# Keeping all experts' weights in SBUF for a stage of routed feed-forward tiles, instead of loading one expert's weights from DRAM per tile

**Profiler page.** How to read it: one execution, slowest core, us unless ns; L and a number is a source line. 1 busy time by engine, 2 the same in 40 slices (tenths; PEclk the granted TensorE clock), 3 DMA queues, 4 the chain that set the end, 5 groups by cost and what they waited for, 6 DMA issues and landing times.

```text
span 2649.1 us, 60031 instructions
## 1 busy us (share of the span) xinstructions
PE 2375.5 (90%) x18363; PEld 1325.4 (50%) x18363; DVE 1810.4 (68%) x7946; ACT 1688.1 (64%) x2796; POOL 1780.6 (67%) x2141
## 2 busy tenths in 40 slices
PE   2899999999989878999999999988999999999888
PEld 1344444444448764544444545444444444444687
DVE  4788888888833247767667767767888888887222
ACT  2477777777755435555556555646777777777544
POOL 7679898989546554444445445556889898884565
PEclk9999999999989889999999999999999999999899
DMA  2343433434227684665655646423344343432576
GB/s 78 89 100 94 100 97 89 104 78 107 66 98 243 210 199 98 131 121 110 130 120 118 132 100 133 109 53 79 81 97 93 89 105 79 109 83 54 176 241 194
DMA packets 232049, 303.81 MB, mean 115 GB/s; under 512 B 26020, under 2 KB 194410, under 8 KB 222512
## 3 DMA queue, kind: packets, MB, share of 16 engines
q1 hardware_dynamic: 218752, 269.58, 43.4%
q0 software_dynamic: 12544, 29.47, 3.3%
q10 hardware_dynamic: 432, 0.92, 0.1%
HBM read 216.16 MB, written 86.86 MB: 114 GB/s over the span
## 4 chain that ended last, share of the span: by engine, by line
PE 58%; issue 10%; DVE 9%; ACT 6%; DMA 6%; SPq 5%; POOL 4%; DVEq 0%; POOLq 0%; ACTq 0%
PE ps_pv L1266 13%; PE ps_max L1244 12%; PE ps_scores L1226 10%; DVE masked L1522 6%; PE ps_mix L1139 5%; PE ps_mix L1145 4%; DMA qstack<-mT 4%; PE ps_scores L1324 4%; PE ps_scores L1314 4%; PE ps_scores L1229 3%; ACT probs L907 3%; PE ps_mix L1135 3%; SPq L543 2%; SPq L528 1%; ACT rot L932 1%
## 5 line engine op out<-in xcount | busy, mean ns | idle before, releaser
L1522 DVE CUSTOM_DVE_ANT_0 masked<-ps_max,con 128x512 bf16<-128x512 f32 (+3 forms) x3072 | 1394.8, 487 | 471.9 <-PE ps_max L1244 447.6
L907 ACT ACTIVATE probs<-ps_scores 128x1024 f32<-128x1024 f32 x960 | 972.0, 1019 | 409.0 <-PE ps_scores L1229 237.4
L1244 PE MATMUL ps_max<-kstack,qstack 112*128 112x512 bf16 (+3 forms) x3072 | 770.6, 306 | 76.0 <-DVE mx L1522 69.3
L699 POOL TENSOR_SCALAR_AFFINE_SELECT probs<-probs 128x512 f32<-128x512 f32 x768 | 477.8, 637 | 407.4 <-ACT probs L907 405.6
L1226 PE MATMUL ps_scores<-qstack,kstack 113*128 113x512 bf16 (+3 forms) x3072 | 672.4, 301 | 59.1 <-ACT probs L907 42.5
L1266 PE MATMUL ps_pv<-probs,vones 128*18 128x512 f32 (+3 forms) x6144 | 530.8, 441 | 11.3 <-POOL probs L699 11.3
L1244 PEld LDWEIGHTS ps_max<-kstack,qstack 112*128 112x128 bf16 x3072 | 259.0, 99 | 540.4 <-DVE mx L1522 394.7
L1226 PEld LDWEIGHTS ps_scores<-qstack,kstack 113*128 113x128 bf16 x3072 | 280.6, 98 | 211.6 <-ACT probs L907 43.5
L1229 PE MATMUL ps_scores<-qrope,krope 128*128 128x512 bf16 (+3 forms) x1024 | 271.7, 300 | 0.0
L1522 DVE DVE_READ_ACCUMULATOR2_ANT mx<- 128x1 f32 x3072 | 252.9, 82 | 0.0
L1266 PEld LDWEIGHTS ps_pv<-probs,vones 128*18 128x18 f32 x6144 | 123.5, 97 | 240.3 <-issue 199.6
(11 more groups left out here) (156 smaller groups left out, 3013.1 us busy)
## 6 DMA issues: line engine op xcount, KB each, us to landing
probs<-wexp_dram SPq DMA_DIRECT2D x76, 578.0 KB, 4.9
kstack<-k_dram SPq DMA_DIRECT2D x576, 64.0 KB
tok<-sorted_dram SPq DMA_DIRECT2D x76, 257.0 KB
q_dram<-qparts SPq DMA_DIRECT2D x48, 384.0 KB, 2.7
k_dram<-kparts SPq DMA_DIRECT2D x48, 384.0 KB, 2.6
qstack<-q_dram SPq DMA_DIRECT2D x96, 192.0 KB
qstack<-r_dram SPq DMA_DIRECT2D x64, 256.0 KB
kstack<-r_dram SPq DMA_DIRECT2D x64, 256.0 KB
```

Source lines behind the costliest of these rows:

```text
L699: last = pool.affine_select(out=v, in_=v, compare_op=ALU.is_ge, fill=0.0, base=0, pattern=[[0, 4], [1, P]], channel_multiplier=-1)
L907: act.activation(probs[quad % 2][:, piece, :], ps_scores[c % 2][:, :], ACT.Exp, scale=s["scale"])\
L1244: last = pe.matmul(ps[:, k * width:(k + 1) * width], qstack[par][0:s["krows"], h + k, i * P:(i + 1) * P], kstack[par][0:s["krows"], h + k, ...
L1522: last = dve.tensor_tensor_reduce(masked[n % 2][:, k * width:(k + 1) * width], ps_max[n % 2][:, k * width:(k + 1) * width], const("mask")[ ...
```

**Old kernel.**

- time, median of 3: 2645.27 us (2642.64 to 2650.47)
- the profiled execution: 2650.8 us, span 2649.1 us
- busy: PE, DVE, ACT, POOL: 2375.5, 1810.4, 1688.1, 1780.6 us
- weights, DRAM to SBUF (`probs<-wexp_dram`): 76 transfers of 578.0 KB, 4.9 us each from issue to landing
- rows, DRAM to SBUF (`tok<-sorted_dram`): 76 transfers of 257.0 KB
- ReLU on ACT, L1060, 128x256: 304, mean 470 ns
- first matmul of `up` (L1314), last one: 784.0 us, 2634.3 us
- clearing a tail on POOL, L680, 770 to 960 us: 8 in 8.1 us
- storing half a tile on POOL, L856: 152, mean 990 and 994 ns

**Task.**

```python
def moe(x, gate_w, gate_b, W1, b1, W2, b2):      # 4 experts, 128 -> 512 -> 128
    logits = x @ gate_w.T + gate_b
    top = jnp.argmax(logits, axis=-1)
    onehot = jax.nn.one_hot(top, N_EXPERTS, dtype=x.dtype)
    h = jax.nn.relu(jnp.einsum('btd,ehd->bteh', x, W1) + b1)
    y = jnp.einsum('bteh,edh->bted', h, W2) + b2
    return jnp.einsum('bted,bte->btd', y, onehot)

def _L0_ffn_ref(x, ...):
    x = x + mla_attention(rmsnorm(x, norm1_w), ...)   # 16 heads of 8, causal
    x = x + moe(rmsnorm(x, norm2_w), ...)
    return x

x = x + 0.5 * _L0_ffn_ref(_layernorm(x), ...)
x = x + _L0_attn_ref(_layernorm(x), ...)              # 16 heads, causal, with a rotary part
x = x + 0.5 * _L0_ffn_ref(_layernorm(x), ...)
```

**Modification.** The weights of all four experts are laid into one `probs` buffer near the end of the attention before each stage (four transfers from the kernel's inputs), and the copy of them in DRAM, which eight transfers made during a1, is gone. Each engine reads the tile's expert from the plan into a register (`value_load`) and addresses the weights by it. `up` takes its weights from a buffer into which ScalarE copies 516 columns per tile; `down` and `finish` address the large buffer directly. Rows are loaded three tiles ahead, the first three tiles from the last slot of the last sequence's step, where SyncE also loads the weights one slot earlier. GpSimd clears two tails per tile instead of one, from the same tile on (tile 9).

```diff
-LOADED_AHEAD = 2
+LOADED_AHEAD = 3
+WUP = HID + HK
+W2_AT = E * WUP
+B2_AT = W2_AT + E * HK * D
+WALL = B2_AT + E * D
+WEIGHTS_SLOT, ROWS_SLOT, WEIGHT_LOADS = 18, 19, 4
...
+        w1buf = [flat[1][:, at + YBUFS * TB * D + n * WUP:at + YBUFS * TB * D + (n + 1) * WUP] for n in range(2)]
-        wexp = [flat[0][:, n * WROW:(n + 1) * WROW] for n in range(WBUFS)]
+        wexp = flat[0][:, 0:WALL]
...
+        def expert_of(eng, s, i):
+            g, j = divmod(i, TILES)
+            if j == 0:
+                wait_alone(eng, s["plan_link"], (s["stage"] * GROUPS + g + 1) * PLAN_LINKS, spare)
+            if i == 0:
+                wait_alone(eng, s["weights_in"], STORE * WEIGHT_LOADS * (s["stage"] + 1), spare)
+            return eng.value_load(plan[g][0:1, 1, j:j + 1], min_val=0, max_val=E - 1)
...
+            def load_weights():
+                b = s["first"] + B - 1
+                wait_alone(sp, s["pv_ready"], 3 * (QUADS * b + 3), spare)
+                up_part = wexp[:, 0:W2_AT].rearrange("p (e c) -> p e c", e=E)
+                for name, to in (("w1", up_part[:, :, 0:HID]), ("b1", up_part[:, :, HID:WUP]),
+                                 ("w2", wexp[:, W2_AT:B2_AT].rearrange("p (e c) -> p e c", e=E))):
+                    at, n = W128[name]
+                    sp.dma_start(to, w128_in[:, at:at + n].rearrange("p (e c) -> p e c", e=E)).then_inc(exp_sems["weights_in"], 16)
+                b2 = b2_in.rearrange("(o e) d -> o (e d)", o=1).broadcast_to([P, E * D])
+                sp.dma_start(wexp[:, B2_AT:WALL], b2).then_inc(exp_sems["weights_in"], 16)
...
+                    if s["ffn"] and t - s["first"] == B - 1 and slot == WEIGHTS_SLOT:
+                        load_weights()
+                    if s["ffn"] and t - s["first"] == B - 1 and slot == ROWS_SLOT:
+                        for i in range(LOADED_AHEAD):
+                            load_tile(sp, s["experts"], i)
...
             def load_tile(i):                      # moved; now load_tile(sp, s, i)
...
-                e = sp.value_load(plan[g][0:1, 1, j:j + 1], min_val=0, max_val=E - 1)
-                if i == 0:
-                    wait_alone(sp, attn["pv_ready"], 3 * (QUADS * (attn["first"] + B - 1) + 3), spare)
-                if n >= WBUFS:
-                    wait_alone(sp, s["y_ready"], 2 * (n - WBUFS + 1), spare)
-                sp.dma_start(wexp[n % WBUFS], wexp_dram[bass.ds(e, 1), :, :].rearrange("o p c -> p (o c)"))\
-                    .then_inc(s[f"w_in{n % WBUFS}"], 16)
...
-                if TAILS_TILE <= i < TAILS_TILE + E * TB:
-                    s["before"]["clear_tail"](s["before"], 1, i - TAILS_TILE)
+                for n in range(E * TB):
+                    if i == TAILS_TILE + n // 2:
+                        s["before"]["clear_tail"](s["before"], 1, n)
...
+            def pick(i):
+                n, e = first + i, expert_of(act, s, i)
+                if n >= 2:
+                    act.wait_ge(s["up_ready"], HK * (n - 1))
+                    act.wait_ge(s["relu_done"], HK * (n - 1))
+                act.activation(w1buf[n % 2], wexp[:, bass.ds(e * WUP, WUP)], ACT.Copy).then_inc(s["w1_ready"], 1)
+
             for i in range(-1, STAGE + 1):
                 n = first + i
+                if i + 1 < STAGE:
+                    pick(i + 1)
...
             def up(n):
-                name = f"w_in{n % WBUFS}"
-                pe.wait_ge(s[name], STORE * (n // WBUFS + 1))
+                pe.wait_ge(s["w1_ready"], n + 1)
...
-            def down(n):
+            def down(n, e):
...
-                                         wexp[n % WBUFS][:, W2_AT + k * D:W2_AT + (k + 1) * D], start=(k == 0), stop=(k == HK - 1))
+                                         wexp[:, bass.ds(e * (HK * D) + W2_AT + k * D, D)], start=(k == 0), stop=(k == HK - 1))
...
                     up(first + i)
+                    expert_before, expert = expert, expert_of(pe, s, i)
...
             def finish(n, g, j):
+                e = expert_of(dve, s, g * TILES + j)
...
-                b2 = wexp[n % WBUFS][:, B2_AT:WROW].rearrange("p (o d) -> p o d", o=1).broadcast_to([P, TB, D])
+                b2 = wexp[:, bass.ds(e * D + B2_AT, D)].rearrange("p (o d) -> p o d", o=1).broadcast_to([P, TB, D])
```

More of the change, by code:

```diff
@@ L132 @@
 HK = HID // P
-W1_AT, W2_AT, B1_AT, B2_AT = 0, HID, HID + HK * D, HID + HK * D + HK
-WROW = B2_AT + D
-WBUFS, TOKBUFS, TURNED, YBUFS = 4, 5, 3, 4
+WUP = HID + HK
[3 more added lines that the diff above has]
+WEIGHTS_SLOT, ROWS_SLOT, WEIGHT_LOADS = 18, 19, 4
+TOKBUFS, TURNED, YBUFS = 5, 3, 4
 PLAN_LINKS = 21
@@ L138 @@
 SKIP = 1 << 20
-WEXP_AT = 1, 2, 3, 4, 5, 6, 7, 8
 OFFSETS = (1e-5, 1e-11, float(2 * T), float(2 * T - B * T))
@@ L216, in macaron_program @@
         sorted_dram = dram("sorted_dram", (SORTED, ROW))
-        wexp_dram = dram("wexp_dram", (E, P, WROW))
         x1_dram = dram("x1_dram", (B, T, D))
@@ L340, in macaron_program @@
         at += TURNED * ROWS
+        w1buf = [flat[1][:, at + YBUFS * TB * D + n * WUP:at + YBUFS * TB * D + (n + 1) * WUP] for n in range(2)]
         tok = [sb(f"tok{n}", [P, TB, ROW]) for n in range(TOKBUFS)]
         yexp = [flat[1][:, at + n * TB * D:at + (n + 1) * TB * D].rearrange("p (i d) -> p i d", i=TB) for n in range(YBUFS)]
-        wexp = [flat[0][:, n * WROW:(n + 1) * WROW] for n in range(WBUFS)]
+        wexp = flat[0][:, 0:WALL]
         loaded, cleared, folded, spare = sem("loaded"), sem("cleared"), sem("folded"), sem("spare")
         loaded_late, joined = sem("loaded_late"), sem("joined")
-        tails_set, wexp_made, ones_set = sem("tails_set"), sem("wexp_made"), sem("ones_set")
+        tails_set, ones_set = sem("tails_set"), sem("ones_set")
         SETUP_LOADS, LATE_LOADS = 3, 3
-        WEXP_DMAS = 8
         CLEARED = 2 + 2 * 2 + E + 1 + len(OFFSETS) + GROUPS * E + 1 + 3 + 2 + 2
@@ L367, in macaron_program @@
         MLA_ONLY = "ra_ready r_cos r_sin r_full r_hi r_rest r_mid r_lo r_saved"
-        EXPERTS = ("plan_link tile_link tok_in0 tok_in1 tok_in2 tok_in3 tok_in4 w_in0 w_in1 w_in2 w_in3 tT_ready tT_taken "
+        EXPERTS = ("plan_link tile_link tok_in0 tok_in1 tok_in2 tok_in3 tok_in4 weights_in w1_ready tT_ready tT_taken "
                    "up_ready relu_done down_ready y_ready y_out0 y_out1 y_out2 y_out3")
@@ L397, in macaron_program @@
         e2 = phase(exp_sems, before=a3, stage=1, dst=out)
+        a1["experts"], a3["experts"] = e1, e2
+        def expert_of(eng, s, i):
[5 more added lines that the diff above has]
+            return eng.value_load(plan[g][0:1, 1, j:j + 1], min_val=0, max_val=E - 1)
         def tiles_stored(eng, s, groups=GROUPS):
@@ L490, in macaron_program, with place_of, load_tile @@
         block = ctx.enter_context(nc.Block())
+        def place_of(row):
+            return sorted_dram[bass.ds(row * ROWS, ROWS), :].rearrange("(p i) d -> p i d", i=TB)
+        def load_tile(sp, s, i):
+            g, j = divmod(i, TILES)
+            n = s["stage"] * STAGE + i
+            attn = s["before"]
+            if j == 0:
+                wait_alone(sp, attn["scattered"], STORE * NT * (attn["first"] + GROUP * (g + 1)), spare)
+                wait_alone(sp, tails_set, (s["stage"] * GROUPS + g + 1) * STORE * E * TB, spare)
+                wait_alone(sp, s["plan_link"], (s["stage"] * GROUPS + g + 1) * PLAN_LINKS, spare)
+            row = sp.value_load(plan[g][0:1, 0, j:j + 1], min_val=0, max_val=LAST_TILE)
+            if n >= TOKBUFS:
+                wait_alone(sp, s["y_ready"], 2 * (n - TOKBUFS + 1), spare)
+            sp.dma_start(tok[n % TOKBUFS][:, :, :], place_of(row)).then_inc(s[f"tok_in{n % TOKBUFS}"], 16)
         def sp_attention(sp, s):
@@ L580, in step @@
                         b, buf = now
-                        if s is a1 and isinstance(b, int) and b in WEXP_AT:
-                            make_wexp(WEXP_AT.index(b))
                         save(b, buf, "k", kparts, k_dram[buf].rearrange("c d h n -> (d h) c n"))
@@ L619, in sp_experts @@
         def sp_experts(sp, s, drain, prologue):
[L621 to L638, removed]
-                e = sp.value_load(plan[g][0:1, 1, j:j + 1], min_val=0, max_val=E - 1)
-                if i == 0:
-                    wait_alone(sp, attn["pv_ready"], 3 * (QUADS * (attn["first"] + B - 1) + 3), spare)
-                if n >= WBUFS:
-                    wait_alone(sp, s["y_ready"], 2 * (n - WBUFS + 1), spare)
-                sp.dma_start(wexp[n % WBUFS], wexp_dram[bass.ds(e, 1), :, :].rearrange("o p c -> p (o c)"))\
-                    .then_inc(s[f"w_in{n % WBUFS}"], 16)
-            for i in range(LOADED_AHEAD):
-                load_tile(i)
             for i in range(0, STAGE + 1):
                 if i + LOADED_AHEAD < STAGE:
-                    load_tile(i + LOADED_AHEAD)
+                    load_tile(sp, s, i + LOADED_AHEAD)
                 drain_beside(s, drain, i)
@@ L1049, in act_experts @@
```

(21 more changed lines are left out.)

**Forecast.** TensorE was taken to set the pace at 3.74 us per tile, with the rows' arrival on the path. Gains of 7, about 12 and 3 us against 3 us charged: 2645 - 22 + 3 = 2626 us, range 2610 to 2660.

**Effect.** The kernel now needs 0.93% less time.

The changed kernel takes 2623.74 us (median of four, 2617.17 to 2625.12) against 2646.13 us for the kernel before in the same series. The medians differ by 22.4 us. The ratio is 0.9907, 95% interval 0.9891 to 0.9923, so the change makes the kernel about 0.9% faster, between 20 and 29 us. The profiled execution's span is 2622.7 us, where it was 2649.1 us.

A forecast was written before the change was run, and what follows sets the result against it.

The forecast's parts named there:

- the tails: Group border, both expert stages: clearing two tails per tile covers row waits of 7.2 us and one of two of 6.8.
- the slow matmuls: TensorE, right after the waits for rows: matmuls that run slowly there, counted as 3 us more gained.
- How far the tails come forward: GpSimd, expert stages: last tail comes four tiles earlier, about 15 us, less the stores that queue behind.
- The third tile of lead: Row loads, first stage: with a DMA queue without the weights, it should shrink the other 6.8 us wait.
- the other wait: First stage, TensorE: the second 6.8 us wait for rows, expected to shrink, not covered by the tails.
- the 5 us of this term: First stage: the part of the second 6.8 us row wait counted as gained, within the about 12 us.
- removing 76 transfers gains little by itself: Expert stages: at 3.74 us per tile the weight transfers are hidden, so taking 76 away gains little alone.
- The added work: Expert stages: ScalarE's weight copy, first weights, register reads and address arithmetic, charged 3 us together.
- the strongest danger: TensorE's sequencer not far enough ahead: 0.5 us more per tile, 38 us, giving 2661 us; chance of slower 0.20.
- 0.94 us was the bound: ScalarE, each tile: copying 516 columns takes at most 0.94 us, judged by two ReLUs of 256 columns.

**Why the forecast was right, and where its steps were off.**

The forecast was 2626 us, 20 us faster, within 2610 to 2660; measured were 2623.74 us, 22.4 us faster by the medians. The difference of 2.4 us lies within what the runs can resolve: the interval of the gain is 20 to 29 us.

For what follows: the program has two expert stages of 38 tiles, and in each a border, where the tiles pass from the first group of 19 to the second. A tile is transposed (`turn`) and projected (`up`, `down`) on TensorE and completed on VectorE (`finish`). A tail is the clearing of rows behind an expert's last token, which GpSimd does.

**The main cause is the tails.** The second group's rows may be loaded only when GpSimd has cleared the tails of that group, one indirect transfer per tile from tile 9 on. GpSimd was full then: a tail and two stores took 3.88 us per tile, more than a tile's 3.74 us. So the tails ended late and TensorE waited about 7 us for rows at the border in each stage, with about 2 us more each for matmuls at the lower clock after it. With two tails per tile and nothing else changed, the kernel took 2628.81 us against 2647.33, 18.5 us less, and both border waits were gone. With only the tails put back in the changed kernel it took 2641.21 us, and border waits of 7.1 and 7.9 us stood again. The forecast named this cause, and its size of these waits was right. For the slow matmuls it took 3 us in all. After the border wait of the second stage, `turn` and `down` took 1.75 us more than at full clock. All three waits for rows had such matmuls behind them, which makes about 5 us, so that term was about 2 us too small.

**How far the tails come forward.** The forecast took four tiles, about 15 us, less the stores that queue behind. Measured from the start of the second stage, the last tail is issued 9.5 us earlier and the rows 9.6 us earlier. That left 2.3 us to spare. The queueing was real: a store that stood behind the tails made VectorE wait 3.92 us in the changed kernel, by which TensorE lost about 0.3 us; with the tails alone changed, VectorE waited 5.34 us and TensorE 2.7 us.

**The third tile of lead was credited with the other wait, and that step was wrong in its cause.** The first stage had a second wait for rows, 6.8 us, near its end. The forecast put the end of it down to two things together, the lead of three tiles and a DMA queue without the weights. The runs take them apart. With resident weights and a lead of two tiles the wait was 0.9 us where it had been 6.8. With three tiles of lead and weights still loaded per tile it turned into waits for weights: 19.7 us in all with the rows issued first (2643.7 us), 8.1 us with the weights first (2633.54 us). The first is worse than the tails alone (2628.81 us), the second not better. In the kernel before, the late load had been issued at 939.65 us behind thirteen loads for the next attention and 578 KB of weights, with the DMA engines over 90% busy, and took 11.75 us to land; a usual one takes about 3. The Trainium skill's page "DMA: Bandwidth & Descriptors", section "Two DMAs through the same engine are not ordered", says that descriptors of one queue on one engine start in order, though they are pipelined. The 11.75 us against 3 us fit that; how much of it was the order in the queue and how much the full engines, no run separates.

**What that wait was worth.** The forecast counted about 5 us of its 6.8. In the profiles the first stage is 9.2 us shorter than with the tails alone (first to last `up` 181.3 against 190.5 us), but the next attention's first masking on GpSimd starts only 4.2 us earlier (1000.0 against 1004.2 us). A likely reason, which no run isolates, is that attention's own chain of maxima on VectorE, which runs beside the tiles. In time, resident weights on top of the tails gave 2627.24 against 2628.81 us, which is inside the intervals. Alone they gave 2644.43 against 2646.18 us, ratio 0.9995 (0.9981 to 1.0009): nothing that can be measured. So the 5 us of this term are not shown in the time. That the total was met is in part luck: this term was too large, and that for the slow matmuls too small. That removing 76 transfers gains little by itself was foreseen and held.

**The added work.** The forecast charged 3 us, and named as the strongest danger that TensorE's sequencer would lose 0.5 us per tile to reading a register and to address arithmetic, 38 us in all. The undisturbed tile took 3.74 us before and after, so this danger did not come. ScalarE's copy took 0.64 us where 0.94 us was the bound. In an undisturbed tile it sits in ScalarE's pause before the ReLUs of the next tile, which shrank from 1.75 to 1.21 us. The added work does cost something where the other engines are late already. After making the second group's plan, VectorE reads the tile's expert before it can start `finish`, and `down` waits 1.3 us for it, once in each stage, in every kernel with resident weights and in none without. In the first stage a wait of `up` for ScalarE grew from 3.1 to 3.8 us, as the copy (0.63 us) stood in front of the ReLUs. That is about 3 us of waits on TensorE, the size of the charge, but on VectorE's and ScalarE's side and not on TensorE's sequencer. The last of the first weights for the second stage took 7.41 us and landed 2 us before the first `up`, which waited 0.6 us, as long as before.

**Still open.** The whole change measured 3.5 us better than the same with rows two tiles ahead (2623.74 against 2627.24 us), and 2641.21 stands against 2644.43 us with the tails undone. Both point the same way, but the intervals of each pair overlap, and no wait of that size is seen in the traces.

**What to carry to other kernels.**

When an engine waits once, at a border, look for what the late transfer itself had to wait for: here a housekeeping step that shared a fully loaded engine with the stores. Moving it forward was worth 18.5 us, against nothing measurable for taking 42.6 MB off the DMA engines. Transfers that a ring of buffers only just hides leave no room for reordering: more lead for one stream can make the other late. A small addition that is hidden where its engine pauses can still be seen where that engine is late.

**What the runs showed of the hardware that was not expected.**

- The operand addresses of `down`, 16 matmul instructions per tile in the trace, taken from a register, and a register loaded from SBUF for each tile, cost TensorE nothing visible: `down` took 1.79 us with and without. The two visible pieces of the register load took 0.31 and 0.16 us on ScalarE and 0.30 and 0.19 us on VectorE, and there, right behind the plan, they stood in the chain of waits.
- With each 578 KB transfer issued just behind a row load (1.15 us later than it), at a usual landing time of 4.9 us, TensorE's waits for weights were 19.7 us in all, against 2.1 us in the other order and with the rows a tile later. The time was 15 us longer, of which the two expert stages account for about 10.
- A 257 KB load landed in 2.8 us as a median with the weights resident, and in 11.75 us at the end of the first stage of the kernel before, with DMA engines over 90% busy.
